# Recommendation tower on one core: loads reordered, part of the next first layer ahead of the gathers, products without a reader in waits

### Which function is being tuned?

```python
s = jnp.sum(x, axis=-1)                    # x: (2048, 32, 64), the picked rows
z = s[:, ROW] * s[:, COL]                  # 496 pairs
h = jnp.concatenate([z, dense_ctx], axis=1)
h = jnp.maximum(h @ W_top1 + b_top1, 0.0)  # 512 -> 512
h = jnp.maximum(h @ W_top2 + b_top2, 0.0)  # 512 -> 256
y = h @ W_top3                             # 256 -> 1
```

### Which lines change?

Two scanned tables serve from tile 2 on and the third from tile 3, the fourth from tile 6 (before: tiles 2, 3, 5, 7), so 106 gathers are left of 114. The block numbers of tile 2 and the second layer's weights are loaded ahead of the scanned tables, and the gathers' index ahead of the first block numbers. For tiles 1 to 3 a step of TensorE's program (`early_step`) runs the second layer of tile t and the first half (`ks` 0 and 1) of the first layer of tile t+1 before it uses the gathered sums of tile t+1; the second half follows them. VectorE's and ScalarE's programs are put in the same order, with the pieces of scanned tables at new places (`EARLY_PLAN`). `keep_busy` and `keep_first` issue products whose result nothing reads.

```diff
-FIRST_TILE = [2, 3, 5, 7]
+FIRST_TILE = [2, 2, 3, 6]
+EARLY = 3
-PLAN = {0: (0, 4, 5), 1: (0, 4, 5), 2: (0, 0, 3), 3: (3, 0, 3), 4: (0, 0, 3), 5: (3, 0, 3)}
+EARLY_PLAN = [(3, 6, 2, 1), (0, 6, 2, 1), (0, 6, 0, 0)]
+PLAN = {3: (0, 0, 4), 4: (2, 0, 3)}
...
-            if t == 0:
+            if t <= EARLY:
                 return (ps_h1[0][:, 0:TB], ps_h1[1][:, 0:TB], ps_h2[:, 0:TB], ps_s[:, TB:2 * TB])[n]
...
             sp.dma_start(W3_sb[:, :], W3).then_inc(weights_in, 16)
-            sp.wait_ge(tables_split, 2)
-            load_scanned(0)
+            load_blocks(2)
+            sp.dma_start(W2_sb[:, :, :], W2.rearrange("(k p) n -> p k n", p=P)).then_inc(weights_in, 16)
+            sp.wait_ge(row_picked, LOOK_NUMBER[0, False, LOOKS - 1] + 1)
+            load_rows(2)
+            load_dense(1)
             sp.wait_ge(keys_found, 2)
...
-            load_dense(1)
-            sp.dma_start(W2_sb[:, :, :], W2.rearrange("(k p) n -> p k n", p=P)).then_inc(weights_in, 16)
-            load_blocks(2)
-            sp.wait_ge(row_picked, LOOK_NUMBER[0, False, LOOKS - 1] + 1)
-            load_rows(2)
+            sp.wait_ge(tables_split, LOOKS)
+            load_scanned(0)
+            load_scanned(1)
             sp.wait_ge(keys_stored, 32)
             load_keys(2)
-            sp.wait_ge(tables_split, LOOKS)
-            load_scanned(1)
...
-                for s in [s for s in range(2, NS) if FIRST_TILE[s - 2] == t + 1]:
-                    sp.wait_ge(scan_summed, (s - 1) * PIECES)
-                    load_scanned(s)
...
+                if t < NS - 2:
+                    sp.wait_ge(scan_summed, (t + 1) * PIECES)
+                    load_scanned(t + 2)
...
+            act.dma_start(index[:, :, :], ids_rows).then_inc(index_in, 16)
             act.dma_start(first_number[:, :], ids_first).then_inc(first_in, 16)
-            act.dma_start(index[:, :, :], ids_rows).then_inc(index_in, 16)
...
+            for t in range(EARLY):
+                weigh_at, gather_at, split_at, end_at = EARLY_PLAN[t]
                 build_onehot(t + 2)
+                pick_rows(t + 2, 0)
+                pick_rows(t + 2, 1)
+                multiply_pairs(t + 1, 0)
+                pick_rows(t + 2, 2)
+                sum_pieces(weigh_at)
+                weigh_units(t)
+                sum_pieces(gather_at)
                 if SCANS[t + 1]:
                     build_scan_onehot(t + 1)
                 pick_scan_rows(t + 1)
                 sum_gathered(t + 1, 0)
                 split_gathered(t + 1)
+                sum_pieces(split_at)
+                multiply_pairs(t + 1, 1)
+                sum_pieces(end_at)
...
+            def early_step(t):
+                pe.wait_ge(h1_ready, (t + 1) * KT)
+                sums_of_small(t + 1)
+                pe.wait_ge(onehot_built, t + 2)
+                look_up(t + 2, 0)
+                look_up(t + 2, 1)
+                pair_factors(t + 1, 0)
+                if t == 0:
+                    pe.wait_ge(weights_in, 32)
+                second_layer_part(t, 0)
+                look_up(t + 2, 2)
+                second_layer_part(t, 1)
+                wait_first_half(t + 1)
+                first_layer_part(t + 1, 0, (0, 1))
+                first_layer_part(t + 1, 1, (0, 1))
+                third_layer(t)
+                look_up_scanned(t + 1)
+                pe.wait_ge(y_copied, t + 1)
+                first_layer_part(t + 1, 2, (0, 1))
+                keep_busy(ps_s[:, 0:TB], sel_pair[:, 0, 0, :], sums_t[:, :], 20)
+                sums_of_others(t + 1)
+                pair_factors(t + 1, 1)
+                first_layer_part(t + 1, 3, (0, 1))
+                pe.wait_ge(z_ready, t * 3 + 6)
+                first_layer_part(t + 1, 0, (2, 3))
+                first_layer_part(t + 1, 1, (2, 3)).then_inc(h1_in_psum, 1)
+                first_layer_part(t + 1, 2, (2, 3))
+                first_layer_part(t + 1, 3, (2, 3)).then_inc(h1_in_psum, 1)
+
             def second_layer(t):
+                if t == EARLY:
+                    pe.wait_ge(h1_ready, (t + 1) * KT)
+                    look_up_scanned(t + 1)
                 sums_of_small(t + 1)
...
+            def keep_busy(ps, weights, moving, count):
+                for _ in range(count):
+                    pe.matmul(ps, weights, moving, start=True, stop=True)
+
+            def keep_first(count):
+                keep_busy(ps_h2[:, 0:TB], slot_ones[:, 0:1].broadcast_to([SLOTS, P]), first_block[:, :], 2 * count)
...
             look_up_first(1)
+            pe.wait_ge(rows_copied, LOOKS - 1)
+            keep_first(14)
             look_up_first(2)
+            keep_first(4)
             pe.wait_ge(const_in, 16)
             pe.wait_ge(rows_copied, LOOKS)
             sums_of_small(0)
+            keep_first(2)
             pe.wait_ge(distances_found, 2 * PACKS + 1)
             pair_factors(0, 0)
+            keep_first(5)
...
-            for t in range(1, TILES - 2):
+            for t in range(EARLY):
+                early_step(t)
+            second_layer(EARLY)
+            for t in range(EARLY + 1, TILES - 2):
                 first_layer(t)
                 second_layer(t)
```

More of the change, by code:

```diff
@@ L102 @@
 LOOK_ORDER = [(t, False, i) for t in range(2) for i in range(LOOKS)]
[L103 to L107, removed]
+for step in range(TILES - 1):
+    scan_looks = [(step + 1, True, j) for j in range(scan_banks(step + 1))]
+    small_looks = [(step + 2, False, i) for i in range(LOOKS if step + 2 < TILES else 0)]
+    LOOK_ORDER += small_looks + scan_looks if step < EARLY else scan_looks + small_looks
 LOOK_NUMBER = {look: n for n, look in enumerate(LOOK_ORDER)}
@@ L313, in columns @@
             return slice(sum(ROWS[:g]) * DIM, sum(ROWS[:g + 1]) * DIM)
-        def picks_of(t):
-            look = (t, True, scan_banks(t) - 1) if scan_banks(t) else (t, False, LOOKS - 1)
-            return LOOK_NUMBER[look] + 1
         halves = [slice(c * P, (c + 1) * P) for c in range(TILE_CHUNKS)]
@@ L422, in _ @@
                     load_rows(t + 3)
+                if t + 2 < TILES:
+                    sp.wait_ge(h1_in_psum, t * 2 + 2)
+                    load_dense(t + 2)
                 if t + 4 < TILES:
@@ L425, in _ @@
                     load_blocks(t + 4)
-                for s in [s for s in range(2, NS) if FIRST_TILE[s - 2] == t + 1]:
-                    sp.wait_ge(scan_summed, (s - 1) * PIECES)
-                    load_scanned(s)
-                if t + 2 < TILES:
-                    sp.wait_ge(h1_in_psum, t * 2 + 2)
-                    load_dense(t + 2)
                 if t + 3 < TILES:
@@ L519, in _ @@
             act.wait_ge(bias_in, 32)
-            for t in range(TILES - 2):
+            for t in range(EARLY):
                 first_units(t, 0)
-                if t >= 1:
+                first_units(t, 1)
+                copy_sums(2 * t + 3, small_sums)
+                copy_right(t + 1, 0)
+                second_units(t, 0)
+                second_units(t, 1)
+                copy_results(t, t + 1)
+                copy_sums(2 * t + 4, other_sums)
+                copy_right(t + 1, 1)
+            for t in range(EARLY, TILES - 2):
+                first_units(t, 0)
+                if t > EARLY:
                     copy_results(t - 1, t)
@@ L684, in _, with sum_pieces @@
             summed = [0]
-            def sum_pieces(t, place):
-                for _ in range(PLAN[t][place] if t in PLAN else 0):
+            def sum_pieces(count):
+                for _ in range(count):
                     s, k = divmod(summed[0], PIECES)
@@ L766, in _ @@
             pick_rows(1, 2)
-            for t in range(TILES - 2):
+            for t in range(EARLY):
+                weigh_at, gather_at, split_at, end_at = EARLY_PLAN[t]
                 build_onehot(t + 2)
-                if t >= 1:
-                    weigh_units(t - 1)
+                pick_rows(t + 2, 0)
[5 more added lines that the diff above has]
+                sum_pieces(gather_at)
                 if SCANS[t + 1]:
                     build_scan_onehot(t + 1)
-                sum_pieces(t, 0)
                 pick_scan_rows(t + 1)
@@ L777, in _ @@
                 split_gathered(t + 1)
-                sum_pieces(t, 1)
+                sum_pieces(split_at)
+                multiply_pairs(t + 1, 1)
+                sum_pieces(end_at)
+            for t in range(EARLY, TILES - 2):
+                onehot_at, split_at, end_at = PLAN[t] if t in PLAN else (0, 0, 0)
+                build_onehot(t + 2)
+                if t > EARLY:
+                    weigh_units(t - 1)
+                build_scan_onehot(t + 1)
+                sum_pieces(onehot_at)
+                pick_scan_rows(t + 1)
+                sum_gathered(t + 1, 0)
+                split_gathered(t + 1)
+                sum_pieces(split_at)
                 pick_rows(t + 2, 0)
@@ L783, in _ @@
                 multiply_pairs(t + 1, 1)
-                sum_pieces(t, 2)
+                sum_pieces(end_at)
```

(12 more changed lines are left out.)

### What does the profiler show before the change?

One profiled execution on the slowest core, in us unless ns is written; L12 is line 12 of the kernel. 1 busy time (PEld: TensorE's weight loads), 2 busy tenths in 40 slices (PEclk: granted clock), 3 DMA queues, 4 the chain that ended last, 5 costly groups with the idle time before them and its releaser, 6 DMA issues.

```text
span 185.2 us, 2478 instructions
## 1 busy us (share of the span) xinstructions
PE 139.8 (75%) x890; PEld 103.7 (56%) x890; DVE 121.4 (66%) x219; ACT 57.4 (31%) x120; POOL 116.9 (63%) x118
## 2 busy tenths in 40 slices
PE   0834115995044896944999999799999999999795
PEld 0411003764013583732867787486778768779684
DVE  4699995741048898078896698788769978714000
ACT  3999402013001212221223323232332241242342
POOL 0677787877788778777787787788778776000000
PEclk9999999999855699799799999999999999999999
DMA  5999999999999997999329999630240111000000
GB/s 183 344 380 387 373 387 349 337 382 372 312 366 387 351 342 241 317 387 351 81 78 320 380 374 338 217 71 20 61 84 19 23 32 25 7 0 0 0 4 0
DMA packets 20240, 40.19 MB, mean 217 GB/s; under 512 B 5060, under 2 KB 8292, under 8 KB 20228
## 3 DMA queue, kind: packets, MB, share of 16 engines
q1 hardware_dynamic: 16256, 36.16, 56.0%
q0 software_dynamic: 3648, 3.74, 7.8%
q10 hardware_dynamic: 324, 0.13, 0.3%
HBM read 39.84 MB, written 0.18 MB: 216 GB/s over the span
## 4 chain that ended last, share of the span: by engine, by line
POOL 43%; PE 33%; issue 14%; DMA 6%; ACT 2%; DVE 1%; ACTq 0%; DVEq 0%
POOL gathered L458 43%; PE ps_h1b L885 6%; PE ps_h1a L885 6%; PE ps_h L911 4%; DMA gathered<-in_tbl,index 4%; PE ps_s L911 4%; PE ps_h1a L1027 2%; DMA index<-in_ids_rows 2%; PE ps_look L842 2%; PE ps_left L873 1%; PE ps_look L827 1%; PE ps_h L1036 1%; PE ps_s L1036 1%; PE ps_look L1027 1%; PE ps_h L881 1%
## 5 line engine op out<-in xcount | busy, mean ns | idle before, releaser
L458 POOL DMA_INDIRECT gathered<-in_tbl,index x114 | 116.7, 1024 | 39.5 <-issue 34.4
L673 DVE TENSOR_REDUCE scan_parts<-rows 128x11 f32<-128x704 f32 x36 | 29.4, 876 | 0.0
L885 PE MATMUL ps_h1b<-z,W_sb 128*128 128x256 f32 x104 | 27.1, 406 | 0.0
L885 PE MATMUL ps_h1a<-z,W_sb 128*128 128x256 f32 x104 | 24.8, 391 | 1.6 <-issue 1.5
L827 PE MATMUL ps_look<-onehot,sum_parts 128*32 128x256 bf16 x192 | 9.7, 309 | 20.5 <-DVE sum_parts L591 11.0
L885 PEld LDWEIGHTS ps_h1a<-z,W_sb 128*128 128x128 f32 x104 | 20.1, 195 | 5.0 <-issue 2.3
L885 PEld LDWEIGHTS ps_h1b<-z,W_sb 128*128 128x128 f32 x104 | 21.0, 207 | 3.0
L614 DVE SCALAR_TENSOR_TENSOR picked<-row_all,ids_sb,ps_look 128x512 bf16<-128x512 uint8 x24 | 17.2, 742 | 6.9 <-PE ps_look L827 6.9
L596 DVE TENSOR_SCALAR onehot<-block_all,ids_sb 128x6144 bf16<-128x6144 bf16 x7 | 13.3, 1905 | 8.7 <-DMA block_all<-blocks_dram 8.7
L827 PEld LDWEIGHTS ps_look<-onehot,sum_parts 128*32 128x32 bf16 x192 | 3.8, 100 | 26.2 <-issue 10.2
L735 DVE TENSOR_REDUCE sum_parts<-rows 128x8 f32<-128x512 f32 (+1 forms) x23 | 16.0, 742 | 2.0 <-DMA rows<-in_small_tables 1.9
(11 more groups left out here) (110 smaller groups left out, 167.7 us busy)
## 6 DMA issues: line engine op xcount, KB each, us to landing
rows<-in_scan_tables SPq DMA_DIRECT2D x36, 352.0 KB, 9.8
block_all<-blocks_dram SPq DMA_DIRECT2D x14, 768.0 KB, 14.0
rows<-in_small_tables SPq DMA_DIRECT2D x11, 320.0 KB, 6.6
rows<-in_small_tables SPq DMA_DIRECT2D x12, 256.0 KB, 7.1
gathered<-in_tbl,index POOLq DMA_INDIRECT x114, 2.3
row_all<-row_dram SPq DMA_DIRECT2D x28, 48.0 KB, 8.3
W_sb<-in_W SPq DMA_DIRECT2D x4, 256.0 KB, 11.1
W_sb<-in_W SPq DMA_DIRECT2D x1, 512.0 KB, 11.3
```

Of the source, the lines that this page charges most:

```text
L458: pool.indirect_dma_start(gathered[:, b, n, :], None, tables[GATHERED[f]], bass.IndirectOffsetOnAxis(index[:, t * TILE_CHUNKS + c, f:f + 1 ...
L673: dve.tensor_reduce(scan_parts[:, s, first:first + PIECE_ROWS], scan_rows[s % 2][:, k * PIECE_ROWS * DIM:(k + 1) * PIECE_ROWS * DIM].rearr ...
L885: last = pe.matmul(ps_first(t, n), W1_sb[:, k, n * P:(n + 1) * P], z[:, t % 2, k, :], start=(k == 0), stop=(k == KT - 1))
```

### How fast was the old version?

| | before |
|---|---|
| median of 3 runs | 187.79 us (186.47 to 188.13) |
| profiled execution, its own time | 187.03 us |
| its span | 185.2 us |
| TensorE busy | 139.8 us (75%) |
| VectorE busy | 121.4 us (66%) |
| GpSimd busy (114 gathers) | 116.9 us (63%) |
| TensorE idle, waiting for one-hots of the small tables | 7.9 us, once |
| TensorE idle, waiting for gathered sums | 6.5 us, 3 times |
| bytes moved by DMA | 40.19 MB |

### Did it help?

The kernel now needs 6.0% more time.

The changed kernel takes 199.01 us (median of 4 runs, 197.87 to 199.71) against 187.96 us of the kernel before in the same session (4 runs): a ratio of 1.0595, 95% interval 1.0544 to 1.0647. It is slower by about 11 us; the side of the prediction was right and the size was not.

What follows compares the result with a forecast made beforehand. Bound: a TensorE-VectorE ring until tile 3's second layer, then packed TensorE. Steps 1 and 2 lose the 11 us won in step 0 and 6 us more; less some for overlap, 191.5 us, range 184 to 197.5.

Steps and rivals of the forecast that it cites:

- this ring: Steps 1 and 2: TensorE's scanned lookups wait for VectorE's weighing, six pieces and one-hots; some 26 us a step.
- the term that it put at nothing: Products that nothing reads, throughout the kernel: claimed to mostly fill waits, with no time added to the sum.
- What counts is when the second layer of tile 3 starts: TensorE works without a gap from there to the end; start predicted near 124 us instead of 118.3.
- Step 0 ends near 66 us, against 77: Step 0 gains 11 us: its one-hot comes sooner and half the first layer precedes the gather sums.
- The way from step 2's end to tile 3's second layer: Between step 2's end near 118 us and the second layer of tile 3 near 124 us.
- A share may overlap better than added: Part of the chain of steps may overlap better than the sum, so an unstated amount was taken off.
- If steps 1 and 2 take 21 us: VectorE's pieces slip under TensorE's work; tile 3's second layer starts 5 us earlier, kernel about 183 us; faster: chance 0.30.

### Why was the prediction wrong in size?

The main cause of the loss is the place of six pieces in VectorE's program (a piece is a ninth of a table that is loaded whole and summed). Using the second scanned table from tile 2 and the third from tile 3 means that their last six pieces must be summed before the scanned one-hots of that tile, and in the new order they stand between the weighing of the second layer and those one-hots. TensorE, which runs its program in order, waits 5.6 us for the lookups in each of two steps. With these twelve pieces cut to 1 of 64 numbers, and loads, order and the products that nothing reads untouched, the kernel took 186.5 us instead of 199.0, which is more than the whole loss of 11 us; with the tables back at their old tiles it took 186.1 us.

The prediction had this ring (TensorE waiting for VectorE, which waits for TensorE's and ScalarE's work of the same step) in its sum. The step that failed is the term that it put at nothing, the products that nothing reads: with them alone left out the kernel took 193.3 us, so they cost 5.7 us. Most of that is not a cause beside the six pieces but hangs on them, as it arises behind the wait; with the tables at their old tiles leaving these products out gained nothing measurable in the whole time (187.1 against 186.1 us).

Point by point, with step t for TensorE's program from the small sums of tile t+1 to those of tile t+2:

- *What counts is when the second layer of tile 3 starts, since TensorE is packed from there.* Right, or nearly: TensorE was busy for 63.1 of the last 66.9 us before and for 63.8 of 68.4 us after. The start moved from 118.3 to 129.5 us (11.2 us), and the rest of the kernel grew by 1.5 us: together the 12.7 us of the two spans. The 1.5 us was left out of the sum; some 0.7 us of it is more work on TensorE, the rest waiting.
- *Step 0 ends near 66 us, against 77.* It ended at 69.6. It does profit, but it also began 2.0 us later (46.5 against 44.5 us), some 1.6 us of it because of the products that nothing reads at the kernel's start: with all of them removed it began at 44.9 us and ended at 68.6. What the prediction passed over is that nine pieces stand ahead of tile 1's gathered sums in VectorE's program: these started at 59.75 us, without waiting for their gathers, against 56.29 us before, and TensorE waited 2.7 us for them.
- *Steps 1 and 2 form a ring through VectorE of some 26 us a step, the pieces and not the gathers in the way.* The mechanism was right, the size was short: 28.2 and 28.0 us. The way to the scanned lookups was even shorter than put, 14.1 us into step 1 instead of 16. What followed was longer: 14.1 us from the lookups to the next step, instead of 7 plus 3.5. Without the products that nothing reads it was 11.2 us, and the two steps 24.9 and 25.8 us.
- *The products that nothing reads mostly fill waits.* This is the step that failed. In step 0 they do fill a wait: TensorE still waited 2.7 us behind them for the gathered sums. In steps 1 and 2 TensorE has come late out of its wait; in step 1 the gathered sums were split at 87.5 us and the twenty products kept TensorE from them until 90.2 us. Without them these two steps were 3.3 and 2.3 us shorter.
- *Not in the prediction at all: the clock.* Behind 5.7 us of near idleness the granted clock averaged 0.63 for 7.3 us, against 1.00 for the 7 us behind a wait of 1.1 us when the pieces were cut. Twenty products took 3.50 us instead of 2.35. So the wait was paid a second time: with the pieces cut the scanned lookups started 4.8 and 4.3 us sooner in the step, and they and what follows them, to the end of the twenty products, were another 2.6 and 2.3 us shorter. The Trainium skill, "TensorE: Matmul & The Clock Gate", Part 1, says that an idle array falls back to half of its 2.4 GHz and that activity releases it; the durations here agree in direction, with four products of the first layer at 1.91 us behind the long wait and 1.03 us behind the short one.
- *The way from step 2's end to tile 3's second layer.* The sum put 6 us between 118 and 124 us without saying what they are; it took 3.7 us.
- *A share may overlap better than added, so some was taken off.* The estimate of the chain gave about 6 us of loss and the forecast 3.7. The chain after shows TensorE, ScalarE and VectorE one behind the other through both steps, and even without the products that nothing reads the loss was 2.75%, some 5 us. Nothing should have been taken off. That the sum with nothing taken off, some 193.5 us, is so near the 193.3 us of that kernel is in part luck: step 0 ended 2.6 us later than put, and steps 1 and 2 together and the way behind them were 1.4 and 2.3 us shorter.
- *If steps 1 and 2 take 21 us, the kernel takes about 183 us.* With the pieces cut they took 20.8 and 21.4 us, and the kernel 186.5: step 0 ended at 70.8 us there, not at 66.

The new order as such, with half of the first layer ahead of the gathered sums, and the reordered loads are not what made the kernel slower: together, with the products that nothing reads and the tables at their old tiles, the kernel was about 1% faster than before (ratio 0.9879, 0.9804 to 0.9954). How that divides between order and loads was not tried. Its profile shows one more wait that stands in the new order: in step 2 TensorE waited 3.15 us for a copy of results, and that for the store of tile 0's result to land.

### What carries over to other kernels?

Moving work earlier is paid for in the place where it lands: follow each moved piece through the in-order programs of the engines, and ask whether another engine now waits behind it in a ring, where each piece adds to the step. Where TensorE gets a new wait as long as the 5.6 us here, count with it the half-clock time of the work that comes right behind it. Products that nothing reads cost nothing here only inside a wait (step 0 was 23.2 us with them and 23.7 without); placed behind a wait, they are one more term of the chain.

### What was not expected of the hardware?

The granted clock fell behind the two waits of 5.6 us, and also in step 0 behind the wait of 2.7 us (0.50 from 62 to 64 us), not behind the waits of 1.1 and 1.3 us that remained when the pieces were cut. Behind the long waits its price in a step (2.6 and 2.3 us) was more than half of the 4.8 and 4.3 us by which the shorter wait brought the lookups forward. The products that nothing reads, issued after those waits, ran partly or mostly at the low level themselves: 3.50 and 2.91 us, against 2.35.
